# One PSUM bank exchanged between ScalarE's last decay exponential and VectorE's scan mask and second maximum

### Which function is being tuned?

```python
scores = einsum('bhqd,bhkd->bhqk', q, k) / sqrt(dk)
sc = softmax(where(dam, scores, NEG))
sc = sc * src_mask * dam
distcum = cumsum(sc, axis=-1)
disttot = sum(sc, axis=-1, keepdims=True)
dist = sqrt(clip((disttot - distcum) * pos, 0, None))      # pos[i, j] = |i - j|
te = clip(exp(dist * gamma), 1e-5, 1e5)                    # gamma < 0
scores = where(src_mask & dam, scores * te, NEG)
att = einsum('bhqk,bhkd->bhqd', softmax(scores), v)
```

### Which lines change?

`psE` becomes `psK`. Its first columns hold the scan's mask as bytes (two masks of 512 uint8), and behind them stands the negated second maximum `neg2`, which was in SBUF. The decay exponential is written in place into `W[t]` in SBUF, and its wait for the logits of the tile before is gone. VectorE's setup gets two copies that fill the mask.

```diff
+KEEP_COLS = 2 * H * S // 4
...
-        psE = stack.enter_context(nc.psum_tensor("psE", [P, TOK], F32))
+        psK = stack.enter_context(nc.psum_tensor("psK", [P, TOK], F32))
...
+        keep_bytes = sb("keep_bytes", [P, 2, H * S], U8)
...
-        neg2 = sb("neg2", [P, TB, H])
...
+        keep_ps = psK[:, 0:KEEP_COLS]
+        keep_at = keep_ps.bitcast(U8).rearrange("p (m k) -> p m k", m=2)
+        neg2 = psK[:, KEEP_COLS:KEEP_COLS + TB * H].rearrange("p (t h) -> p t h", t=TB)
...
             def decays(i, layer, c, t):
                 n = tile_no(i, layer, c, t)
                 act.wait_ge(root_done, n + 1)
-                after(act, logits_done, n)
-                nc.scalar.activation(psE[:], W[t][:], ACT.Exp, scale=-1.0).then_inc(te_done, 1)
+                nc.scalar.activation(W[t][:], W[t][:], ACT.Exp, scale=-1.0).then_inc(te_done, 1)
...
             dve.wait_ge(setup_pool, KEEP_DONE)
+            setup(nc.vector.tensor_copy(keep_bytes[:], keep[:]))
+            setup(nc.vector.tensor_copy(keep_ps, keep_bytes[:].rearrange("p m k -> p (m k)").bitcast(F32)))
...
-                nc.vector.tensor_tensor_scan(W[t][:, ::-1], E[t][:, 1:H * S + 1][:, ::-1], keep[:, BMASK[layer]][:, ::-1],
+                nc.vector.tensor_tensor_scan(W[t][:, ::-1], E[t][:, 1:H * S + 1][:, ::-1], keep_at[:, BMASK[layer]][:, ::-1],
                                              0.0, ALU.add, ALU.mult).then_inc(scan_done, 1)
...
-                nc.vector.scalar_tensor_tensor(W[t][:], psE[:], TE_MIN, raw[t][:], ALU.max, ALU.mult).then_inc(logits_done, 1)
+                nc.vector.scalar_tensor_tensor(W[t][:], W[t][:], TE_MIN, raw[t][:], ALU.max, ALU.mult).then_inc(logits_done, 1)
```

More of the change, by code:

```diff
@@ L23 @@
 BF16 = mybir.dt.bfloat16
+U8 = mybir.dt.uint8
 P = 128
```

### What did one profiled run look like?

One profiled execution on the slowest core, in us unless ns is written; L12 is line 12 of the kernel. 1 busy time (PEld: TensorE's weight loads), 2 busy tenths in 40 slices (PEclk: granted clock), 3 DMA queues, 4 the chain that ended last, 5 costly groups with the idle time before them and its releaser, 6 DMA issues.

```text
span 1267.3 us, 23594 instructions
## 1 busy us (share of the span) xinstructions
PE 1105.0 (87%) x6654; PEld 512.4 (40%) x6654; DVE 1100.3 (87%) x2041; ACT 1003.1 (79%) x1845; POOL 904.8 (71%) x993
## 2 busy tenths in 40 slices
PE   3677789999899989989898998989999998999866
PEld 3233344444444444444444444444443444444422
DVE  5676999989898998989899998989899898989561
ACT  2566888888888888888888888888887888888652
POOL 4655978877776877867777787777787687878260
PEclk8779999999999999999999999999999999999977
DMA  5000010100010000000000010001000001000000
GB/s 125 13 17 17 20 25 9 34 17 25 20 30 17 17 27 15 25 23 27 17 26 24 8 32 18 25 18 32 17 20 23 15 25 25 27 18 18 5 13 8
DMA packets 25112, 28.89 MB, mean 23 GB/s; under 512 B 10564, under 2 KB 12532, under 8 KB 25076
## 3 DMA queue, kind: packets, MB, share of 16 engines
q1 hardware_dynamic: 20424, 26.89, 7.9%
q10 hardware_dynamic: 4652, 1.57, 0.7%
HBM read 10.87 MB, written 4.98 MB: 13 GB/s over the span
## 4 chain that ended last, share of the span: by engine, by line
PE 31%; DVE 24%; issue 15%; ACT 14%; POOL 9%; DMA 4%; SPq 2%; DVEq 0%; POOLq 0%; ACTq 0%
POOL tree L928 7%; PE psJ L506 6%; DVE W L756 5%; PE psS L427 5%; DVE neg L777 4%; DVE W L773 4%; PE psJ L497 4%; ACT vx L627 3%; DMA xT<-in_x 3%; DVE E L748 3%; DVE neg L741 3%; PE psO L453 2%; PE psJ L470 2%; PE psT L382 2%; POOL W L943 2%
## 5 line engine op out<-in xcount | busy, mean ns | idle before, releaser
L928 POOL TENSOR_TENSOR tree<-tree 128x128 f32<-128x128 f32 (+1 forms) x384 | 306.6, 799 | 30.1
L936 POOL TENSOR_TENSOR W<-W,decay 128x512 f32<-128x512 f32 x192 | 243.8, 1270 | 75.1 <-DVE W L756 75.1
L756 DVE TENSOR_TENSOR_SCAN W<-E,keep 128x512 f32<-128x512 f32 x192 | 279.0, 1453 | 5.2 <-ACT E L578 5.2
L928 POOL TENSOR_TENSOR tree<-E 128x256 f32<-128x256 f32 x192 | 150.5, 784 | 157.9 <-ACT E L578 156.3
L943 POOL TENSOR_TENSOR W<-W,rden 128x512 f32<-128x512 f32 x192 | 200.1, 1042 | 50.2 <-DVE rden L766 47.1
L427 PE MATMUL psS<-kx,kh 128*64 128x512 f32 x768 | 214.6, 638 | 0.0
L578 ACT ACTIVATE E<-E 128x512 f32<-128x512 f32 x192 | 120.5, 628 | 68.2 <-DVE E L748 67.9
L589 ACT ACTIVATE W<-W,small 128x512 f32<-128x512 f32 x192 | 138.4, 721 | 38.1 <-POOL W L943 36.5
L382 PE MATMUL psT<-identf,W 128*128 128x128 f32 x768 | 124.9, 287 | 40.9 <-DVE W L781 40.9
L773 DVE SCALAR_TENSOR_TENSOR W<-psE,raw 128x512 f32<-128x512 f32 x192 | 130.7, 681 | 30.6 <-ACT psE L601 30.3
L453 PEld LDWEIGHTS psO<-vx,PT 128*64 128x64 f32 x3072 | 107.9, 140 | 112.7 <-issue 92.8
(11 more groups left out here) (105 smaller groups left out, 1630.6 us busy)
## 6 DMA issues: line engine op xcount, KB each, us to landing
kx<-kh SPq DMA_DIRECT2D x384, 32.0 KB, 1.9
xT<-in_ctx SPq DMA_DIRECT2D x16, 256.0 KB, 2.6
xT<-in_x SPq DMA_DIRECT2D x16, 256.0 KB, 2.6
out<-outT SPq DMA_DIRECT2D x16, 256.0 KB, 2.0
skew<-hidden ACTq DMA_DIRECT2D x1, 768.0 KB
hT<-skew ACTq DMA_DIRECT2D x2, 384.0 KB, 5.6
kx<-in_L_xattn_w SPq DMA_DIRECT2D x1, 512.0 KB, 4.2
w1T<-in_L_xattn_w SPq DMA_DIRECT2D x1, 512.0 KB, 5.7
```

What stands on the lines that cost most here:

```text
L756: nc.vector.tensor_tensor_scan(W[t][:, ::-1], E[t][:, 1:H * S + 1][:, ::-1], keep[:, BMASK[layer]][:, ::-1], 0.0, ALU.add, ALU.mult).then_ ...
L928: nc.gpsimd.tensor_tensor(tree[k][:], src[:, :, 0:half], src[:, :, half:2 * half], ALU.add).then_inc(tree_step, 1)
L936: nc.gpsimd.tensor_tensor(W[t][:], W[t][:], decay[:, layer], ALU.mult).then_inc(decay_done, 1)
```

### What were the times without the change?

| | before |
| --- | --- |
| median of 3 runs | 1265.22 us (1264.64 to 1266.06) |
| the profiled execution, its own time | 1269.45 us |
| its span in the trace | 1267.3 us |
| VectorE (DVE) busy | 1100.3 us, 87% |
| TensorE (PE) busy | 1105.0 us, 87% |
| ScalarE (ACT) busy | 1003.1 us, 79% |
| GpSimd (POOL) busy | 904.8 us, 71% |
| mean granted TensorE clock | 0.96 |
| scan, L756 | 192 times, 1453 ns each |

### What was expected?

The prediction took VectorE to bound the kernel: -65 (shift), -147 (scan) and +69 (logits) make -143 ns a step, -27 us over 192 tiles; two thirds, -18, plus 1 for setup gave 1248 us, range 1224 to 1266.

### Faster or slower?

Change in run time: +2.1%.

| | before | after |
| --- | --- | --- |
| median | 1265.43 us (4 runs) | 1291.13 us (4 runs, 1289.06 to 1295.77) |
| ratio to before | | 1.0208, 95% interval 1.018 to 1.0237 |
| profiled execution, its own time and its span | 1269.45, 1267.3 us | 1290.71, 1288.6 us |
| VectorE busy | 1100.3 us | 1128.9 us |
| TensorE busy | 1105.0 us | 1088.8 us |

The ratios compare mean times, and a run more than 1.5% above the fastest of its kernel is left out of them.

What follows compares the result with a forecast made beforehand.

Steps and rivals of the forecast that it cites:

- VectorE sets the pace, so its nanoseconds mostly come back: Full pipeline: VectorE steps of about 6.03 us bound the kernel, so time taken from every step should mostly come back.
- the two thirds: Share of VectorE's 27 us saving expected to reach the end, -18 us, as the other engines' waits are interleaved.
- The second shift falls to about 691 ns: VectorE's second shift, one input now in PSUM: from 756 ns on average to about 691, -65 ns a step.
- The scan falls to about 1300 ns: VectorE's scan, mask now in PSUM: to about 1300 ns, between its mean and its minimum, -147 ns a step.
- The logits go from 681 to about 750 ns (+69): VectorE's logits, now reading two SBUF streams: from 681 to about 750 ns, +69 a step, against the gain.
- ScalarE pays 31 ns a step, of which little counts: ScalarE's exponential into SBUF: 630 against 599 ns, +31 a step; with ScalarE busy 79%, little reaches the end.
- The dropped wait had cost nothing: ScalarE's exponential: its removed wait for the logits had cost nothing, as no idle time stood before it.
- GpSimd's tree may gain a little: GpSimd's tree sums: a possible small gain, with no size given.
- The strongest way to the other side: bytes read backwards from PSUM, 1283 us: Scan's byte mask costs 60 ns more instead of less: +95 ns a step, about 1283 us; slower overall had 0.14.
- Setup, about 1 us: VectorE's setup: two added copies may cost a microsecond or two, put at +1 us.

### Why was the prediction wrong?

The prediction was 1248 us, range 1224 to 1266, with a chance of 0.14 for slower; the time was 1291.13 us. The main cause of the loss: with the decay exponential in SBUF the logits read both inputs from SBUF, and GpSimd's 1.04 us product with `rden` (the first softmax's reciprocal denominators) runs just when they are issued. They stand still until it ends, and went from 681 to 1136 ns, +87 us of VectorE time over 192 tiles, against 59 us that the scan and the shift saved.

- **VectorE sets the pace, so its nanoseconds mostly come back.** Right near the old time, and the two thirds that were put on it were low: +155 ns a step, 29.8 us in all, came out as +25.7. With GpSimd's product cut into two instructions VectorE's step was 83 ns shorter than before the change, 16 us in all, and the kernel 13 us faster. It ends further down: with the logits' second input taken from PSUM, raw scores left out, VectorE's step lost some 300 ns against before, or 58 us, but the kernel only 29 (1240.62 us, 2.2%); TensorE was then busy for 659 of the 700 us between 400 and 1100.
- **The second shift falls to about 691 ns.** Right: 687.
- **The scan falls to about 1300 ns.** The right way and too small: 1212 (-241 where -147 was written). Every scan took what an undisturbed one took before. The spread was read rightly as a meeting with GpSimd, but a mean put between the old mean and the minimum had no ground; the minimum was the answer.
- **The logits go from 681 to about 750 ns (+69).** This is the step that failed; it measured 1136 (+455). The figure was borrowed from the mean of the second shift, another instruction with two SBUF inputs at another place of the step. The shift's median was its undisturbed 693: it mostly met no instruction that held it for long. The logits come right after the two short operations that follow the first reciprocal, and that reciprocal is what releases GpSimd's product, which starts about 0.14 us after it ends, if GpSimd is free. They started inside it in 115 of 138 cases between 300 and 1150 us, and ended 0.54 to 0.55 us after it in all of them.
- **ScalarE pays 31 ns a step, of which little counts.** The size was right: 599 to 627 ns. What it costs by itself no run shows; the kernel whose logits took their second input from PSUM paid it too and was faster than before.
- **The dropped wait had cost nothing.** Right: with it put back the changed kernel took 1.0213 of before, against 1.0208 without.
- **GpSimd's tree may gain a little.** It gained more: GpSimd was busy for 814.0 us instead of 904.8, as its smaller sums no longer stood beside the scan. Its first sum lost, now held by the logits.
- **The strongest way to the other side: bytes read backwards from PSUM, 1283 us.** The side was right and the mechanism was not: the scan with a byte mask took its old minimum. The loss came by the logits, which the prediction had put at 69 ns, so it is luck that this figure lies near the 1291.13 us.
- **The second maximum** was in no sum: written to PSUM it takes 695 ns instead of 686.
- **Setup, about 1 us.** The two copies take 630 and 428 ns, and the first maximum starts at 37.4 us instead of 36.7.

The trace before held the price of the failed step, that of the logits, already. There, too, 115 of the 141 logits of that stretch start inside the product, and with one input in PSUM they take 0.68 us all the same; and the second shift, with two SBUF inputs, ends 0.55 us after the sum of the tree in which it starts (705.01 and 705.56):

```profile
703.29 1.04 POOL L943 TENSOR_TENSOR W<-W,rden 128x512 f32<-128x512 f32 x1
703.35 0.68 DVE L773 SCALAR_TENSOR_TENSOR W<-psE,raw 128x512 f32<-128x512 f32 x1
...
704.29 0.72 POOL L928 TENSOR_TENSOR tree<-E 128x256 f32<-128x256 f32 x1
...
704.78 0.78 DVE L781 TENSOR_TENSOR W<-W,neg 128x512 f32<-128x512 f32 x1
```

An estimate from these rows: what is left of the product at 703.35 is 0.98 us, and with the 0.55 the logits would take 1.5. Worked out so for all 141, with 0.69 us where it comes to less or they meet nothing, the mean is 1.17 us; the changed kernel had 1.14 in that stretch.

That the logits are the cause rests on runs from both sides. With the exponential moved alone, mask and maximum left in SBUF, the kernel took 1338.49 us (one run) against 1269.48 of the kernel before on that chip. The logits' second input moved to PSUM made the changed kernel 2.2% faster than before. And GpSimd's product cut into two instructions, nothing else touched, brought the logits to 897 ns and the changed kernel to 1255.98 us, 0.9883 of before. An attempt to shift the product in time, with the reciprocal that releases it put ahead of the first shift, did not help (1.0189 of before): GpSimd was then still busy with its product with `decay`, and the logits met the product or GpSimd's next instruction all the same (1068 ns).

The Trainium skill, "SBUF — State Buffer", section "Who interferes with whom", states that a VectorE instruction with two SBUF inputs contends with a GpSimd instruction that reads SBUF, and that one with at most one, outside VectorE's 2-port perf modes, does not. In its section "SBUF: two separate sides" it states that whichever of the two starts first holds the shared port pair (the way into SBUF that both engines use) for its whole instruction. The traces agree: with one SBUF input the logits took 676 to 689 ns whatever GpSimd did, and with two they ended 0.54 to 0.55 us after the product in all 115 cases.

What stays open: whether a GpSimd instruction that only writes SBUF would hold the logits was not tried, as the product and the sums all read and write it. The kernel with both the decays and the mask in PSUM was not tried either, as all eight banks are taken. That TensorE is what limits the kernel with the logits' second input in PSUM is read from its trace, and no run tests it.

### What carries over to other kernels?

Count for each VectorE instruction how many tensors it reads from SBUF, and for each of those with two, look in the timeline for the GpSimd instruction that runs at its place in the step; its cost is close to its own undisturbed minimum plus what is left of that instruction (here 0.14 us less than that sum), not the mean of its like elsewhere. Place in PSUM is worth what it takes off the wait: here 455 ns a step for the logits' second input, 309 for the scan's and the shift's together. Where the meeting can't be avoided, shorter GpSimd instructions bound the wait (logits 1136 to 897 ns here). Releasing GpSimd's instruction earlier gave little here, as GpSimd was not free.

### What did the runs show of the hardware?

- Holding goes both ways: the logits wait for the product, and the tree's sum, or the second half of the product (1.63 us for the pair instead of 1.18), then waits for the logits.
- A held VectorE instruction ends sooner after the release than it takes undisturbed: logits and second shift 0.55 us instead of 0.69, the scan of the kernel before 1.08 instead of 1.21. That 0.13 to 0.14 us of its start run under the wait is one reading of this.
- Between two GpSimd instructions issued back to back the waiting VectorE instruction got its turn: in 83 cases of 141 the logits started in the first half of the product and ended 0.55 us after that half.
- A scan with its second input as bytes in PSUM, read backwards, took 1212 ns, as the float32 mask in SBUF at its best (1209); a maximum written to PSUM took 695 ns instead of 686.
